# Weighted expert outputs added to the output rows by indirect transfers, one tile at a time, in a cross-attention and mixture-of-experts kernel

## The chip, the cores and the metric

The kernel runs on one core of a Trainium2 chip. The metric is the device time of one execution in microseconds (us), the median of several runs. All durations below are of one profiled execution.

## The reference

Two batches of 2048 tokens with 512 features pass a cross-attention and then a feed-forward layer with six experts, of which each token uses the best two. Cut to what matters:

```python
x = x + xattn(layernorm(x), ctx, mask, W_out)          # 16 heads, 128 keys
z = einsum('btd,ed->bte', layernorm(x), proj_w)        # router, 6 numbers a token
logits = -(6 - tanh(z / 0.3) @ anchors.T) * 0.5 / clip(routing_temp, 0.1)
topk_logits, topk_idx = top_k(logits, 2)
topk_w = softmax(topk_logits)
expert_weights = sum_k onehot(topk_idx)[k] * topk_w[k] # two non-zero gates a token
h = gelu(einsum('btd,edh->bteh', layernorm(x), w1))    # 512 -> 256
x = x + einsum('bteh,ehd,bte->btd', h, w2, expert_weights)
```

So every output row is the attention's result plus two expert rows, each times its gate.

## The kernel before

There are three stages, written out by hand for each engine with semaphores; nothing reorders them.

**Attention** (`attention_loop`), to about 310 us. It writes the attention output of each block of 512 tokens to DRAM.

**Middle** (`middle_loop`), eight blocks of 512 tokens. PE projects, DVE adds the residual (`residual`, L1140) into the SBUF tile `x2`, SP stores it to the DRAM tensor `x2_d` (`store_rows`), and ACT normalises `x2` in place. The router gives each token its two experts, the two gates and a row in the gathered tensor `xs_d`, where the tokens of an expert lie together. POOL then scatters the normalised rows of `x2` into `xs_d` by eight indirect transfers a block (L742), each of 128 rows of 512 floats (256 KB). The gates stay in SBUF in `share`, the rows of the experts' outputs in `out_row` (`rows_of_tokens`).

**Experts** (`expert_loop`). Tokens come in 74 tiles of 128 rows (`NT` = 37 for each batch, with padding rows that are zero). The work of a tile runs over a software pipeline of several steps (`tl`): SP loads it from `xs_d` (L563); PE transposes it (L1522); ACT and DVE split it into a high and a low part `xgH` and `xgL` (L930, L1275); PE multiplies by `w1` in three passes (L1533 to L1535); ACT applies gelu (L937); PE transposes (L1543) and ACT and DVE split again (L943, L1281); PE multiplies by `w2` (L1554 to L1556); DVE copies the result from PSUM to `ysb`, which has two buffers (L1288); SP stores it in order to the DRAM tensor `y_d` (L598).

**Putting together** runs beside the experts of batch 1 for batch 0 and alone at the end for batch 1. For each of the 16 tiles of 128 tokens of a batch, DVE stages the indices and gates (`stage`, L1251 and L1254), POOL gathers the two expert rows of each token from `y_d` into `yg` by two indirect transfers (`fetch_outputs`, L762), DVE multiplies each by its gate and adds it to the residual row (`add`, L1262 and L1266), and SP stores the row to the output. The residual rows of batch 0 come back through `x2c` and those of batch 1 through `x2t`. For batch 1 this is `combine_loop`; it starts when the last `y_d` store has landed.

Each engine does its instructions in order. SP issues all plain transfers, in the order in which they are written; POOL issues the indirect ones. At the start of i = 2 of the expert loop SP waits for batch 1's tables (`fill_up(1)`, L544 and L548) before it issues more loads and stores.

Of the kernel before, what the change touches and what calls it, by code (L numbers as in the profile page):

```python
# [23 lines left out]
ALU = mybir.AluOpType  # L24
# [15 lines left out]
def xattn_moe(nc, x, ctx_in, mask, w_out, proj_w, anchors, routing_temp, w1, w2, out):  # L40
# [18 lines left out]
    CPI = 2  # L59
    TAIL = 4  # L60
# [15 lines left out]
    out_rows = out.rearrange("b (n p) d -> (b n) p d", p=P)  # L76
# [8 lines left out]
    x2_d = dram("x2_d", [nblk, 4, P, emb], F32)  # L85
    xs_d = dram("xs_d", [batches * rows, emb], F32)
    x2_rows = x2_d.rearrange("n t p d -> (n t) p d")
    y_d = [dram(f"y{b}_d", [NT * P, emb], F32) for b in range(batches)]

    ctx = ExitStack()  # L90
    with ctx:
# [31 lines left out]
        zeros = sb("zeros", [P, emb])  # L123
        used = sb("used", [P, batches, blk_per_batch + 1, EXPERTS])
        place = sb("place", [P, nblk * 4, 2])
        out_row = sb("out_row", [P, nblk * 4, 2], U32)
        share = sb("share", [P, nblk * 4, 2])
# [37 lines left out]
        x2 = sb("x2", [P, 4, 4, emb])  # L165
# [27 lines left out]
        wgt = sb("wgt", [P, 4, EXPERTS])  # L193
# [4 lines left out]
        pwgt = sb("pwgt", [P, 2, 4, EXPERTS])  # L198
# [38 lines left out]
        offset = sb("offset", [P, EXPERTS])  # L237
        shift = sb("shift", [P, EXPERTS])
        bounds = sb("bounds", [P, EXPERTS])
        within = sb("within", [P, 2 * btiles, EXPERTS])  # L240
        moved = sb("moved", [P, 2 * btiles])
        assert cursor[0] <= nc.sbuf_usable_end
        cursor[0] = att_end

        xg = sb("xg", [P, 4, emb])

        sidx = sb("sidx", [P, TAIL, 2], U32)
        wst = sb("wst", [P, TAIL, 2])
        xgH = sb("xgH", [P, 2, kchunks, P], F32R)
        xgL = sb("xgL", [P, 2, kchunks, P], F32R)  # L250
# [3 lines left out]
        ysb = sb("ysb", [P, 2, emb])  # L254
        yg = sb("yg", [P, TAIL, 2, emb])
        x2c = sb("x2c", [P, CPI, emb])
        x2t = sb("x2t", [P, btiles, emb])
# [17 lines left out]
        def sems(name, n):  # L275
# [36 lines left out]
        sel_done, pl, pl_ready, used_done, place_done, share_done, scattered = (  # L312
            sem("sel_done"), sem("pl"), sem("pl_ready"), sem("used_done"), sem("place_done"), sem("share_done"),
            [sems(f"scattered{p}_", 4) for p in range(2)])
        s_zero, pad_zero, s_pos, tb, tab_done = sem("s_zero"), sems("pad_zero", batches), sem("s_pos"), sem("tb"), sem("tab_done")
        wr_in, wH_done, wL_done = sems("wr_in", 4), sem("wH_done"), sem("wL_done")
# [4 lines left out]
        y_ready, yc_done, y_out = sem("y_ready"), sem("yc_done"), sems("y_out", 2)  # L321
        sidx_done, yg_in = sems("sidx_done", TAIL), sems("yg_in", TAIL)
        x2c_in, x2t_in = sems("x2c_in", CPI), sem("x2t_in")
        half_done, cmb_done, o_out, o2_out = sems("half_done", TAIL), sems("cmb_done", TAIL), sems("o_out", CPI), sem("o2_out")

# [75 lines left out]
        C0 = -(-(NT + L_YW) // TPI)  # L401
        C1 = C0 + btiles // CPI
        LEAD = C0 - btiles // 2
        assert C1 <= n_iter - 1 and TPI * LEAD >= L_YW

        def expert_loop(eng, body):
            for i in range(LEAD):
                body(i)
            with eng.Fori(LEAD, NT // TPI) as i:
                body(i, combine=False)  # L410
            for i in range(NT // TPI, C0):
                body(i, combine=False)
            for i in range(C0, C0 + 2):
                body(i)
            with eng.Fori(C0 + 2, tiles // TPI - 1) as i:
                body(i)
            for i in range(tiles // TPI - 1, n_iter):
                body(i)


        combined = [btiles // CPI if k < CPI else 0 for k in range(TAIL)]

        def combine_loop(eng, body):

            body(0)
            with eng.Fori(1, btiles // TAIL) as j:
                body(j)
            body(btiles // TAIL)
# [7 lines left out]
        def _(sp):  # L436
# [19 lines left out]
            def load_row(n, t):  # L456
                if live(n, nblk):
                    after(sp, scattered[n % 2][t], 32 * (n // 2 - 1))
                    sp.dma_start(x2[:, n % 4, t, :], x_t[n, t, :, :]).then_inc(xr_in[n % 2], 16)
# [82 lines left out]
            def fill_up(b):  # L542

                sp.wait_ge(tab_done, 4 * (b + 1))  # L544
                sp.load(row_regs, tab_pad[0:1, b, :])
                for e in range(EXPERTS):
                    row = sp.snap(row_regs[e], min_val=0, max_val=batches * rows - P)
                    sp.dma_start(xs_d[bass.ds(row, P), :], zeros[:]).then_inc(pad_zero[b], 16)  # L548
# [16 lines left out]
            sp.wait_ge(s_zero, 1)  # L565
# [7 lines left out]
            def experts(i, combine=True):  # L573
                if isinstance(i, int) and i == 1:
                    for p in range(2):
                        sp.wait_ge(x2_out[p], 64 * nblk // 2)
                if isinstance(i, int) and i == LEAD - 1:

                    scattered_all(1)
                    fill_up(1)  # L580
                if isinstance(i, int) and i == NT // TPI:
# [3 lines left out]
                for k in range(TPI):  # L585
# [5 lines left out]
                    w, p, n = tl(i, k, L_YW)  # L591
                    if live(w, tiles):
                        sp.wait_ge(yc_done, w + 1)
                        if isinstance(w, int):
                            y = y_d[w // NT].rearrange("(t p) d -> t p d", p=P)[w % NT, :, :]
                        else:
                            y = y_d[int(combine)].rearrange("(t p) d -> t p d", p=P)[w - NT * int(combine), :, :]
                        sp.dma_start(y, ysb[:, p, :]).then_inc(y_out[p], 16)  # L598
                    if not combine and k % 2:

                        c = 2 * (i - LEAD) + k // 2
                        sp.dma_start(x2t[:, at1(c), :].squeeze(1), x2_rows[btiles + c, :, :]).then_inc(x2t_in, 16)

                    j = i - C0 - 1
                    q = k - (TPI - CPI)
                    if combine and q >= 0 and live(j, btiles // CPI):
                        sp.wait_ge(cmb_done[q], j + 1)
                        sp.dma_start(out_rows[CPI * j + q, :, :], x2c[:, q, :]).then_inc(o_out[q], 16)

                    j, q = (i - C0 - 1, 1) if k == 0 else (i - C0, 0)  # L610
                    if combine and k in (0, TPI - 1) and live(j, btiles // CPI):
                        after(sp, o_out[q], 16 * j)
                        sp.dma_start(x2c[:, q, :], x2_rows[CPI * j + q, :, :]).then_inc(x2c_in[q], 16)

            expert_loop(sp, experts)

            def put_together(j):
                for k in range(TAIL):
                    if live(j - 1, btiles // TAIL):
                        c = TAIL * (j - 1) + k  # L620
                        sp.wait_ge(cmb_done[k], combined[k] + j)
                        sp.dma_start(out_rows[btiles + c, :, :], x2t[:, at1(c), :].squeeze(1)).then_inc(o2_out, 16)

            combine_loop(sp, put_together)
            for q in range(CPI):
                sp.wait_ge(o_out[q], 16 * (btiles // CPI))
            sp.wait_ge(o2_out, 16 * btiles)
# [3 lines left out]
        def _(pool):  # L631
# [13 lines left out]
            def setup(s):  # L645
# [10 lines left out]
                if s == 2:  # L656
# [6 lines left out]
                    nc.gpsimd.memset(zeros[:], 0.0).then_inc(s_zero, 1)  # L663
# [15 lines left out]
                if s == 4:  # L679
                    pool.wait_ge(s_pos, 7 + batches)  # L680

                    nc.gpsimd.affine_select(out=earlier[:], in_=earlier[:], compare_op=ALU.is_gt, fill=0.0, base=0,
                                            pattern=[[1, P]], channel_multiplier=-1).then_inc(s_pos, 1)
            def step(i, s):
# [35 lines left out]
            def middle(i):  # L720
# [34 lines left out]
            def fetch_outputs(b, q):  # L755

                k, n = q
                pool.wait_ge(sidx_done[k], 2 * n + 2)
                after(pool, cmb_done[k], n)
                apart(pool, s_pool)  # L760
                for z in range(2):
                    nc.gpsimd.indirect_dma_start(yg[:, k, z, :], None, y_d[b],  # L762
                                                 bass.IndirectOffsetOnAxis(ap=sidx[:, k, z:z + 1], axis=0))\
                        .then_inc(yg_in[k], 16)
# [818 lines left out]
```

## Time and profile before

| | us |
|---|---|
| median of 3 runs (770.02 to 772.38) | 771.62 |
| the profiled execution's own time | 764.6 |
| its span in the trace | 762.9 |
| PE busy in the span | 627.7 (82%) |
| DVE busy | 500.0 (66%) |
| ACT busy | 356.5 (47%) |
| POOL busy | 270.8 (36%) |

The chain that ended last lies on PE for 38% of the span, on transfers for 15%, on DVE for 14% and on POOL for 8%. The clock granted to TensorE was 0.934 on the mean. A busy share is a mean over stages with different limits, so the expert stage and the end are to be read from their own stretches.

### The profile page before, as it was taken

The numbers are of one execution on the slowest core, as the hardware profiler recorded it, in microseconds if no ns is written. First come the engines' busy times: TensorE is split into PE (matmuls) and PEld (weight loads), VectorE is DVE, ScalarE is ACT, GpSimd is POOL, SyncE is SP. The second block draws the span as 40 slices with busy tenths as digits, with TensorE's granted clock in tenths as the row PEclk, the third lists the DMA queues.
The fourth block names the chain that finished last, engine by engine and source line by source line (L and its number), as shares of the span: only waits on it lengthen the run. The fifth ranks groups of instructions, "written<-read, shape, count | busy, mean of one in ns | idle before, by whom it ended". The sixth has DMA issues, their size and how long they took to land.

```text
span 762.9 us, 15465 instructions
## 1 busy us (share of the span) xinstructions
PE 627.7 (82%) x4084; PEld 494.5 (65%) x4085; DVE 500.0 (66%) x1037; ACT 356.5 (47%) x675; POOL 270.8 (36%) x393
## 2 busy tenths in 40 slices
PE   3669999999999698899996496999999999999000
PEld 2556666666655276677774395999999988888000
DVE  7457888888877644867785273555555666775565
ACT  4748877878766615564543132333333333332000
POOL 6744344334300024477777700000000321232574
PEclk9999999999999989999996598999999999999655
DMA  5799999899866359589994927655665788887687
GB/s 184 216 256 276 274 262 275 273 270 260 246 201 192 126 189 358 172 297 347 340 356 168 348 92 235 194 179 192 193 193 182 240 291 297 275 275 251 207 286 248
DMA packets 119460, 185.30 MB, mean 243 GB/s; under 512 B 11366, under 2 KB 47206, under 8 KB 119404
## 3 DMA queue, kind: packets, MB, share of 16 engines
q1 hardware_dynamic: 109164, 151.06, 61.9%
q0 software_dynamic: 10240, 33.56, 13.5%
q8 instruction: 26, 0.43, 0.2%
q14 instruction: 30, 0.25, 0.1%
HBM read 102.79 MB, written 81.26 MB: 241 GB/s over the span
## 4 chain that ended last, share of the span: by engine, by line
PE 38%; DMA 15%; DVE 14%; issue 12%; POOL 8%; ACT 7%; SPq 4%; DVEq 1%; ACTq 0%; POOLq 0%
PE ps L1429 4%; PE ps L1533 4%; PE ps L1534 4%; PE ps L1535 4%; PE ps L1372 4%; DMA y_d<-ysb 4%; PE ps L1522 3%; PE ps L1556 3%; PE ps L1554 3%; PE ps L1555 3%; POOL xs_d L742 3%; DVE nmax L1004 3%; DVE newton L1016 3%; ACT rden L861 2%; ACT lnden L858 2%
## 5 line engine op out<-in xcount | busy, mean ns | idle before, releaser
L762 POOL DMA_INDIRECT yg<-y_d,sidx x64 | 63.5, 992 | 253.5 <-DVE wst L1254 230.4
L930 ACT ACTIVATE xgH<-ps 128x512 fp32r<-128x512 f32 x74 | 44.3, 599 | 120.2 <-PE ps L1522 120.2
L1533 PE MATMUL ps<-w1H,xgH 128*128 x296 | 90.4, 305 | 2.1 <-DVE xgL L1275 2.1
L1372 PE MATMUL ps<-kss,qst 98*128 98x256 f32 x512 | 82.0, 295 | 11.7 <-DVE nmax L1004 9.0
L1004 DVE TENSOR_REDUCE nmax<-ps 128x4 f32<-128x512 f32 x128 | 83.7, 677 | 10.7 <-PE ps L1372 10.7
L1372 PEld LDWEIGHTS ps<-kss,qst 98*128 98x128 f32 x512 | 69.7, 191 | 22.7 <-DVE nmax L1004 17.3
L1535 PE MATMUL ps<-w1L,xgH 128*128 x296 | 84.3, 285 | 0.0
L1534 PE MATMUL ps<-w1H,xgL 128*128 x296 | 84.2, 285 | 0.0
L1288 DVE COPY ysb<-ps 128x512 f32<-128x512 f32 x74 | 51.1, 690 | 43.9 <-PE ps L1556 25.8
L1275 DVE TENSOR_TENSOR xgL<-ps,xgH 128x512 fp32r<-128x512 f32 x74 | 51.1, 691 | 30.7 <-ACT xgH L930 30.6
L817 ACT ACTIVATE prob<-ps 128x512 f32<-128x512 f32 x128 | 68.4, 584 | 5.5 <-PE ps L1380 5.3
L742 POOL DMA_INDIRECT xs_d<-x,place_now x64 | 63.1, 986 | 21.6 <-issue 20.1
L1554 PE MATMUL ps<-w2H,hH 128*128 x148 | 64.4, 435 | 0.0
L937 ACT ACTIVATE gel<-ps 128x256 f32<-128x256 f32 x74 | 28.5, 385 | 66.6 <-PE ps L1535 66.6
L1281 DVE TENSOR_TENSOR hL<-ps,hH 128x256 fp32r<-128x256 f32 x74 | 31.3, 422 | 43.2 <-ACT hH L943 43.2
L1522 PE MATMUL ps<-ident,xg 128*128 128x128 f32 x296 | 46.1, 279 | 16.2 <-DMA xg<-xs_d 13.8
L1533 PEld LDWEIGHTS ps<-w1H,xgH 128*128 128x128 f32 x296 | 56.8, 192 | 3.5 <-issue 3.4
L1449 PE MATMUL ps<-woH,atH 128*128 128x512 f32 x128 | 53.4, 417 | 6.9 <-DVE atL L1132 4.5
L1556 PE MATMUL ps<-w2L,hH 128*128 x148 | 58.3, 394 | 0.0
L1555 PE MATMUL ps<-w2H,hL 128*128 x148 | 58.2, 393 | 0.0
L1534 PEld LDWEIGHTS ps<-w1H,xgL 128*128 128x128 f32 x296 | 57.0, 193 | 0.0
L1535 PEld LDWEIGHTS ps<-w1L,xgH 128*128 128x128 f32 x296 | 56.7, 192 | 0.0
(181 smaller groups left out, 1408.5 us busy)
## 6 DMA issues: line engine op xcount, KB each, us to landing
xg<-xs_d SPq DMA_DIRECT2D x74, 256.0 KB, 3.0
y_d<-ysb SPq DMA_DIRECT2D x74, 256.0 KB, 2.6
qst<-qhi_d SPq DMA_DIRECT2D x64, 256.0 KB, 3.7
xin<-in_x SPq DMA_DIRECT2D x32, 256.0 KB, 4.4
qhi_d<-qth SPq DMA_DIRECT2D x32, 256.0 KB, 4.4
qlo_d<-qtl SPq DMA_DIRECT2D x32, 256.0 KB, 4.6
qst<-qlo_d SPq DMA_DIRECT2D x32, 256.0 KB, 4.4
att_d<-atT SPq DMA_DIRECT2D x32, 256.0 KB, 2.1
```

The source lines that it names most:

```text
L742: nc.gpsimd.indirect_dma_start(xs_d, bass.IndirectOffsetOnAxis(ap=place_now[:, n % 2, k, t:t + 1], axis=0), x2[:, n % 4, t, :], None).then ...
L762: nc.gpsimd.indirect_dma_start(yg[:, k, z, :], None, y_d[b], bass.IndirectOffsetOnAxis(ap=sidx[:, k, z:z + 1], axis=0))\
L817: nc.scalar.activation(prob[:, g % 2, h, :], ps[:, B_SC + h % 2, :], ACT.Exp, scale=scale)\
L1004: nc.vector.tensor_reduce(nmax[:, g % 2, t, :], ps[:, B_MX + t % 2, :].rearrange("p (h k) -> p h k", h=hpg), axis=AX.X, op=ALU.max, negate ...
L1372: last = mm(ps[:, B_MX + t % 2, o:o + 2 * keys], qst[0:R_MAX, g, h, t * P:(t + 1) * P], kss[0:R_MAX, stack, c:c + 2 * keys], start=(h % 2 ...
L1522: last = nc.tensor.transpose(ps[:, B_X + p, c * P:(c + 1) * P], xg[:, r, c * P:(c + 1) * P], ident[:])
L1533: mm(o, xgH[:, p, c, :], w1h[:, cols], start=(c == 0), stop=False)
L1534: mm(o, xgL[:, p, c, :], w1h[:, cols], start=False, stop=False)
L1535: last = mm(o, xgH[:, p, c, :], w1l[:, cols], start=False, stop=(c == kchunks - 1))
L1554: mm(o, hH[:, p, c, :], w2h[:, cols], start=(c == 0), stop=False)
L1555: mm(o, hL[:, p, c, :], w2h[:, cols], start=False, stop=False)
L1556: last = mm(o, hH[:, p, c, :], w2l[:, cols], start=False, stop=(c == halves - 1))
```

## The change

- A row of `xs_d` gets 520 floats in place of 512: behind the 512 features stand the token's six gates (`W_COL`) and its row in the output, twice, as an integer (`T_COL`). DVE writes them into `x2` in the middle stage. POOL's scatter of a block now waits for these (`meta_done`).
- The residual rows go straight to the output (`out_t`) in place of `x2_d`.
- In the expert stage DVE picks from the loaded tile the gate of the tile's expert (`pw`, `wrow`) and the token row (`tokens`, then `token_now`, four buffers). The exit from PSUM (L1196 of the changed kernel) is a multiplication by the gate. `ysb` has four buffers in place of two.
- POOL writes each tile with an indirect transfer that adds its 128 rows to those of the output in DRAM (`compute_op=ALU.add`). Before each it waits until the one before has landed (`after(pool, y_out, 16 * w)`). A padding row adds a zero row to a row of the output.
- Removed: `x2_d`, `y_d`, `share`, `out_row`, `rows_of_tokens`, `stage`, `add`, `fetch_outputs`, `x2c`, `x2t`, `combine_loop`. Before its end SP waits for the last addition.

```diff
@@ the middle stage, DVE
-                nc.vector.tensor_tensor(wgt[:], wsel[:], winv[:].unsqueeze(2).to_broadcast([P, 4, EXPERTS]), ALU.mult)\
-                  .then_inc(w_done, 1)
+                for t in range(4):
+                    after(dve, scattered[n % 2][t], 32 * (n // 2 - 1))
+                nc.vector.tensor_tensor(x2[:, n % 4, :, W_COL:W_COL + EXPERTS], wsel[:],
+                                        winv[:].unsqueeze(2).to_broadcast([P, 4, EXPERTS]), ALU.mult).then_inc(meta_done, 1)
+                nc.vector.tensor_copy(x2[:, n % 4, :, T_COL:T_COL + 2].bitcast(I32),
+                                      tokrow[:, n, :].unsqueeze(2).to_broadcast([P, 4, 2])).then_inc(meta_done, 1)
@@ the middle stage, SP and POOL
-                    sp.dma_start(x2_d[n, t, :, :], x2[:, n % 4, t, :]).then_inc(x2_out[n % 2], 16)
+                    sp.dma_start(out_t[n, t, :, :], x2[:, n % 4, t, 0:emb]).then_inc(x2_out[n % 2], 16)
...
                     pool.wait_ge(place_done, n + 1)
+                    pool.wait_ge(meta_done, 2 * n + 2)
@@ the expert stage, SP
                 after(sp, xt_ready, w - 3)
+                after(sp, tr_done, w - 3)
                 apart(sp, s_sync)
                 sp.dma_start(xg[:, p, :], xs_d[bass.ds(row, P), :]).then_inc(xg_in[p], 16)
...
-                        sp.wait_ge(yc_done, w + 1)
...
-                        sp.dma_start(y, ysb[:, p, :]).then_inc(y_out[p], 16)
@@ the expert stage, POOL
-                        fetch_outputs(0, (q, j))
+            for p in range(2):
+                pool.wait_ge(x2_out[p], 64 * nblk // 2)
+
+            def experts(i):
+                for k in range(TPI):
+                    w, p, n = tl(i, k, L_YW, YRING)
+                    if live(w, tiles):
+                        pool.wait_ge(yc_done, w + 1)
+                        pool.wait_ge(tok_done, w + 1)
+                        after(pool, y_out, 16 * w)
+                        apart(pool, s_pool)
+                        nc.gpsimd.indirect_dma_start(
+                            out_flat, bass.IndirectOffsetOnAxis(ap=token_now[:, p:p + 1], axis=0),
+                            ysb[:, p, :], None, compute_op=ALU.add).then_inc(y_out, 16)
@@ the expert stage, DVE
+                        dve.wait_ge(xg_in[q], 16 * (fetched + 1))
+                        apart(dve, s_dve)
+                        nc.vector.tensor_tensor(pw[:, p:p + 1, :], xg[:, q:q + 1, W_COL:W_COL + EXPERTS], gate[:, at1(w), :],
+                                                ALU.mult).then_inc(pw_done, 1)
+                        nc.vector.tensor_copy(tokens[:, at1(w)], xg[:, q, T_COL:T_COL + 1].bitcast(I32)).then_inc(tr_done, 1)
+                        dve.wait_ge(pw_done, w + 1)
+                        apart(dve, s_dve)
+                        nc.vector.tensor_reduce(wrow[:, at1(w)], pw[:, p:p + 1, :], axis=AX.X, op=ALU.add).then_inc(wr_done, 1)
...
+                        dve.wait_ge(tr_done, w + 1)
+                        after(dve, y_out, 16 * (w - YRING + 1))
+                        apart(dve, s_dve)
+                        nc.vector.tensor_copy(token_now[:, r:r + 1], tokens[:, at1(w)]).then_inc(tok_done, 1)
                         dve.wait_ge(y_ready, w + 1)
-                        after(dve, y_out[p], 16 * n)
-                        nc.vector.tensor_copy(ysb[:, p, :], ps[:, B_Y + p, :]).then_inc(yc_done, 1)
+                        dve.wait_ge(wr_done, w + 1)
+                        apart(dve, s_dve)
+                        nc.vector.tensor_scalar(ysb[:, r, :], ps[:, B_Y + p, :], wrow[:, at1(w)], None, ALU.mult).then_inc(yc_done, 1)
@@ the end
-            combine_loop(pool, put_together)
...
-            combine_loop(dve, put_together)
...
+            sp.wait_ge(y_out, 16 * tiles)
```

On POOL the 64 gathers of `yg` in the expert stage and behind it are replaced. First the end of POOL's program before (`yg` is the gathered expert rows, `y_d` their tensor in DRAM; the scatters x24 are the last of the middle stage):

```order
L742 DMA xs_d<-x_96,place_now 31232x512 x24
L409 UNCONDITIONAL_BRANCH
L409 REGISTER_ALU
L409 COMPARE_AND_BRANCH
L762 DMA yg<-y_d,sidx 128x512 x6
L415 UNCONDITIONAL_BRANCH
L415 ISA
L762 DMA yg<-y_d,sidx 128x512 x2
```

and now the same place, where the pieces L715 are the additions into the output:

```order
L690 DMA xs_d<-x_96,place_now 31232x520 x24
L715 DMA out_x<-ysb,token_now 4096x512 x10
L402 UNCONDITIONAL_BRANCH
L402 ISA
L326 ISA
L715 DMA out_x<-ysb,token_now 4096x512
L711 REGISTER_ALU
L326 REGISTER_ALU
```

POOL has 74 additions where it had 64 gathers. The first stands right behind the middle stage's scatters, and not two thirds into the expert stage; each has a wait of its own for the one before.

On DVE two tiles of the expert stage before, ahead of its first loop:

```order
L1275 TENSOR_TENSOR xgL<-ps,xgH 128x512
L1281 TENSOR_TENSOR hL<-ps,hH 128x256
L1288 COPY ysb<-ps 128x512
L1275 TENSOR_TENSOR xgL<-ps,xgH 128x512
L1281 TENSOR_TENSOR hL<-ps,hH 128x256
L1288 COPY ysb<-ps 128x512
```

and one tile and the beginning of the next now:

```order
L1170 TENSOR_TENSOR pw<-xg,gate 128x6
L1172 COPY tokens<-xg 128x1
L1175 TENSOR_REDUCE wrow<-pw 128x1
L1177 TENSOR_TENSOR xgL<-ps,xgH 128x512
L1183 TENSOR_TENSOR hL<-ps,hH 128x256
L1192 CAST token_now<-tokens 128x1
L1196 TENSOR_SCALAR ysb<-ps,wrow 128x512
L1170 TENSOR_TENSOR pw<-xg,gate 128x6
L1172 COPY tokens<-xg 128x1
```

Each tile has four small instructions more on DVE. `token_now` (L1192) waits for the addition of four tiles before, and behind it on DVE stand the exit from PSUM and the next tile's split.

## Rows read from the trace of the kernel before

**Rows 1.** Stretches: busy us of each engine, granted clock, DMA share, GB/s.
```profile
core 0: us, PE busy (x) PEld busy (x) DVE busy (x) ACT busy (x) POOL busy (x), PEclk, DMA share, GB/s
0.00:40.00 40.00, 19.43 (x112) 16.93 (x114) 23.95 (x50) 22.37 (x35) 26.51 (x60) 1.00 0.68 204
...
380.00:400.00 20.00, 19.15 (x112) 15.26 (x111) 17.46 (x55) 10.88 (x18) 15.36 (x17) 1.00 0.92 357
...
500.00:550.00 50.00, 50.00 (x349) 45.60 (x348) 26.10 (x44) 18.23 (x43) 0.00 (x0) 1.00 0.60 192
...
650.00:706.00 56.00, 53.75 (x352) 46.90 (x351) 37.00 (x77) 17.97 (x44) 15.16 (x16) 1.00 0.80 265
706.00:763.00 57.00, 0.33 (x2) 0.00 (x0) 32.27 (x70) 0.00 (x0) 33.04 (x32) 0.53 0.77 246
```

**Rows 2.** Chain that ended last, 30 tiles apart: start, us, what.
```profile
500.23 0.44 PE ps L1522 x4
...
604.33 0.44 PE ps L1522 x4
```

**Rows 3.** Timeline, DVE, first exit from PSUM.
```profile
442.96 0.69 DVE L1288 COPY ysb<-ps 128x512 f32<-128x512 f32 x1 [0.40 <-PE ps L1556]
```

**Rows 4.** Chain around the tables of batch 1.
```profile
455.44 1.26 SPq L545
...
462.99 3.23 DMA y_d<-ysb
466.31 0.69 DVE ysb L1288
```

**Rows 5.** Chain at the last store and the first gathers of the end.
```profile
708.95 2.06 DMA y_d<-ysb
711.04 0.76 issue
711.79 0.32 POOL yg L762
...
713.05 3.49 DMA yg<-y_d,sidx
716.91 0.76 DVE x2t L1262
```

**Rows 6.** Tile place_now, 385 to 400 us: the scatters, issue durations (ns) and landing.
```profile
L742 POOL DMA_INDIRECT xs_d<-x,place_now x8: 963/965/1072, 390.6 to 399.6; - x8
...
DMA to landing us min/median/max: 2.7/2.9/3.3
```

**Rows 7.** Tile yg, 711 to 713 us: a gather with nothing beside it.
```profile
L762 POOL DMA_INDIRECT yg<-y_d,sidx x1: 947/947/947, 711.8 to 711.8; - x1
...
DMA to landing us min/median/max: 3.2/3.2/3.2
```

**Rows 8.** Tile xg, 500 to 550 us: the loads.
```profile
L563 SPq DMA_DIRECT2D xg<-xs_d x15: 339/340/345, 500.3 to 547.6; - x15
...
DMA to landing us min/median/max: 2.5/2.8/3.1
```

**Rows 9.** Tile ysb, 500 to 550 us: the stores.
```profile
L598 SPq DMA_DIRECT2D y_d<-ysb x15: 349/350/350, 501.2 to 549.8; - x15
...
DMA to landing us min/median/max: 2.0/2.1/2.8
```

**Rows 10.** Transfers of the whole run: count, median us to landing.
```profile
xs_d<-x,place_now POOLq DMA_INDIRECT x64, 5.1
yg<-y_d,sidx POOLq DMA_INDIRECT x64, 5.0
```

**Rows 11.** Waits, 480 to 590 us: us in total, times, longest.
```profile
DVE hL L1281 <- ACT hH L943: 25.4, 32, 0.8
DVE ysb L1288 <- PE ps L1556: 17.1, 32, 0.6
DVE xgL L1275 <- ACT xgH L930: 10.7, 32, 0.4
```

**Rows 12.** Groups by line, 436 to 706 us: a small copy on DVE.
```profile
L1254 DVE COPY wst<-share 128x2 f32<-128x2 f32 x8 | 1.3, 169 | 0.4
```

More of the change, by code:

```diff
@@ L75, in xattn_moe @@
     x_t = x.rearrange("b (n t p) d -> (b n) t p d", t=4, p=P)
-    out_rows = out.rearrange("b (n p) d -> (b n) p d", p=P)
+    out_t = out.rearrange("b (n t p) d -> (b n) t p d", t=4, p=P)
+    out_flat = out.rearrange("b s d -> (b s) d")
+    assert batches == 2
     def dram(name, shape, dt):
@@ L84, in xattn_moe @@
     att_d = dram("att_d", [nblk, kchunks, P, 4 * P], F32)
[L85 to L88, printed above, removed]
+    xs_d = dram("xs_d", [batches * rows, XW], F32)
     ctx = ExitStack()
@@ L122, in xattn_moe @@
         thr = sb("thr", [P, EXPERTS, EXPERTS])
-        zeros = sb("zeros", [P, emb])
+        fill = sb("fill", [P, batches, XW])
+        tokrow = sb("tokrow", [P, nblk, 4], I32)
+        gate = sb("gate", [P, tiles, EXPERTS])
         used = sb("used", [P, batches, blk_per_batch + 1, EXPERTS])
-        place = sb("place", [P, nblk * 4, 2])
-        out_row = sb("out_row", [P, nblk * 4, 2], U32)
-        share = sb("share", [P, nblk * 4, 2])
+        place = sb("place", [P, 2, 4])
         tab_row = sb("tab_row", [P, tiles + TPI], I32)
@@ L236, in xattn_moe @@
         trow = sb("trow", [P, NT])
[L237 to L241, printed above, removed]
         assert cursor[0] <= nc.sbuf_usable_end
         cursor[0] = att_end
-        xg = sb("xg", [P, 4, emb])
-        sidx = sb("sidx", [P, TAIL, 2], U32)
-        wst = sb("wst", [P, TAIL, 2])
+        xg = sb("xg", [P, 4, XW])
         xgH = sb("xgH", [P, 2, kchunks, P], F32R)
+        pw = sb("pw", [P, 2, EXPERTS])
+        wrow = sb("wrow", [P, tiles])
+        tokens = sb("tokens", [P, tiles], I32)
+        token_now = sb("token_now", [P, YRING], U32)
+        assert cursor[0] <= att_end + size_of([P, 2, kchunks, blk])
+        cursor[0] = mid_base
         xgL = sb("xgL", [P, 2, kchunks, P], F32R)
@@ L397, in at1 @@
             return slice(v, v + 1) if isinstance(v, int) else bass.ds(v, 1)
[L401 to L404, printed above, removed]
+        HEAD = 4
+        assert TPI * HEAD >= L_YW and HEAD < NT // TPI
         def expert_loop(eng, body):
-            for i in range(LEAD):
+            for i in range(HEAD):
                 body(i)
[L409 to L413, printed above, removed]
+            with eng.Fori(HEAD, tiles // TPI) as i:
                 body(i)
-            with eng.Fori(C0 + 2, tiles // TPI - 1) as i:
+            for i in range(tiles // TPI, n_iter):
                 body(i)
[L417 to L428, printed above, removed]
         N_SETUP_LOADS = 4
@@ L571, in _ @@
                 load_rows(row[k], k, k)
[L573 to L577, printed above, removed]
+            def experts(i):
+                if isinstance(i, int) and i == 2:
                     scattered_all(1)
                     fill_up(1)
-                if isinstance(i, int) and i == NT // TPI:
+                if isinstance(i, int) and i == HEAD - 1:
                     sp.wait_ge(pad_zero[1], 16 * EXPERTS)
@@ L589, in experts @@
                         load_rows(row[k], w, p)
-                    w, p, n = tl(i, k, L_YW)
-                    if live(w, tiles):
-                        sp.wait_ge(yc_done, w + 1)
[L594 to L597, printed above, removed]
-                        sp.dma_start(y, ysb[:, p, :]).then_inc(y_out[p], 16)
[L599 to L613, printed above, removed]
-            expert_loop(sp, experts)
[L617 to L627, printed above, removed]
+            expert_loop(sp, experts)
+            for p in range(2):
+                sp.wait_ge(x2_out[p], 64 * nblk // 2)
+            sp.wait_ge(y_out, 16 * tiles)
         @block.gpsimd
@@ L753, in _, with experts @@
             middle_loop(pool, middle)
[L755 to L764, printed above, removed]
-            def experts(i, combine=True):
-                for k in range(TPI):
-                    j, q = (i - C0 - 1, 1) if k == 0 else (i - C0, 0)
-                    if combine and k in (0, TPI - 1) and live(j, btiles // CPI):
-                        if isinstance(j, int) and j == 0 and q == 0:
-                            for p in range(2):
-                                pool.wait_ge(y_out[p], 16 * ((NT + 1 - p) // 2))
-                        fetch_outputs(0, (q, j))
-            expert_loop(pool, experts)
-            for p in range(2):
-                pool.wait_ge(y_out[p], 16 * ((tiles + 1 - p) // 2))
-            def put_together(j):
-                for k in range(TAIL):
-                    if live(j, btiles // TAIL):
-                        fetch_outputs(1, (k, combined[k] + j))
-            combine_loop(pool, put_together)
+            for p in range(2):
+                pool.wait_ge(x2_out[p], 64 * nblk // 2)
+            def experts(i):
+                for k in range(TPI):
+                    w, p, n = tl(i, k, L_YW, YRING)
[7 more added lines that the diff above has]
+                            ysb[:, p, :], None, compute_op=ALU.add).then_inc(y_out, 16)
+            expert_loop(pool, experts)
         @block.scalar
@@ L1113, in places @@
                                               ALU.mult), n, 5)
[L1114 to L1115 removed]
+                nc.vector.tensor_reduce(place[:], pslot[:], axis=AX.X, op=ALU.add).then_inc(slot_done, 1)
                 dve.wait_ge(slot_done, n + 1)
```

139 lines of the change are left out of this document (41 added, 98 removed).

## The prediction

> **What bounds the kernel now.** I read the stretches first. In the steady part of the expert stage PE is busy for 50.00 of 50.00 us at clock 1.00, DVE for 26.10, and the transfers take 0.60 of their engines' time [rows 1]. PE bounds it, and the reader is to see in the chain what a tile costs: its transposes stand at 500.23 and, 30 tiles on, at 604.33, so 3.47 us a tile [rows 2]. From 706 to 763 us PE is idle, and POOL (33.04 us) and DVE (32.27 us) put batch 1 together [rows 1]: 57 us behind the last tile. Between 650 and 706 PE has lost little (53.75 of 56.00). One more place is lost: SP waits for tables, then fills up, and the store of a finished tile goes out at 462.99, so that the next exit from PSUM is at 466.31 [rows 4].
>
> The profiled execution took 764.6 us for a span of 762.9, so 1.7 us lie around the span. The median of the runs is 7.0 us above it. I work out a span, and add 1.7 and 7.0.
>
> **The change part by part.**
>
> *The end goes.* 32 gathers, 32 multiply-adds and 16 stores of batch 1 run alone from 706 to 763 us, and what stands in their place is one last addition. Worth up to 57 us less one landing, if PE stays the bound.
>
> *The putting together of batch 0 goes.* It lies beside PE's work, which kept 53.75 of 56 us. Worth 2 us, again only if PE stays the bound. So do SP's stores to `y_d` and the way in which they held the exits from PSUM around 456 to 466 us, at most 10 us [rows 4].
>
> *The middle stage.* Two small DVE instructions come and two go in each block, and `x2_d`'s stores become stores to the output, of the same size. A scattered row grows by 8 floats of 512, 1.6%; with the transfers at 0.92 of their time at 380 to 400 us [rows 1], 64 scatters of about 1 us of engine time each (below) cost 1 us in all. At the other bound, if the 32 odd bytes were a piece of their own, it would be some us more. I take 0, since POOL's issue time of 0.96 us [rows 6] and PE's work cover it; if that cover is gone, 1 to 5 us.
>
> *DVE in the expert stage.* Four small instructions a tile, at 0.17 us each by the nearest row [rows 12], are 0.7 us. In 32 tiles DVE waited 25.4 + 17.1 + 10.7 = 53.2 us [rows 11], 1.7 us a tile. So they fit, and I cost them at 0. Were the cover gone, it would be 74 x 0.7 = 52 us.
>
> *One addition a tile, one at a time.* This is the term that decides. A transfer is issued, lands, POOL wakes and issues the next. A period is landing plus wake. If the period is over 3.47 us, POOL's chain and not PE sets the pace: after four tiles `token_now` makes DVE wait, behind it stand the exit from PSUM and the next split, and PE waits for both.
>
> The wake: the last store to `y_d` landed at 711.01, and POOL began its next transfer at 711.79, after 0.76 us of "issue" [rows 5]. I take 0.76.
>
> The landing of an addition is in no row. The nearest rows:
> - A plain scatter of the same 128 rows of 2 KB lands 2.7 us (the least) to 2.9 us (the median) after its issue starts, its 0.96 us of issue included [rows 6]. That is the lower bound: an addition that hides the reading of the old row wholly. 2.7 + 0.76 = 3.46 us a tile, as fast as PE.
> - The upper bound in quiet is a gather and then a scatter, one wholly behind the other: 3.2 [rows 7] + 2.7 = 5.9 us, a period of 6.66. With other transfers in the queue both have medians of 5.0 and 5.1 [rows 10], in all 10.1, a period of 10.9; this is the far end.
> - In between: the old rows must come from DRAM before anything is written. A gather, which reads DRAM, lands 0.5 us later than a scatter, which reads SBUF (3.2 against 2.7); a load 0.5 us later than a store (2.5 against 2.0 at the least) [rows 8, 9]. And the second source is a second transfer's work on the engines: 0.60 of 50 us for 15 loads and 15 stores [rows 1, 8, 9] is 1.0 us of all 16 engines for each 256 KB. So 2.7 + 0.5 + 1.0 = 4.2 us.
>
> I take 4.2, near the middle of 2.7 and 5.9, since both additions to 2.7 come from pairs of rows of this stage. The period is 4.2 + 0.76, rounded to 5.0 us, for register work ahead of each issue. The queue is as quiet as there, since the stores to `y_d` are gone and one load a tile is left.
>
> The trace cannot show what an add inside a transfer costs. The Trainium skill ("Collectives: The Full Stack", The bandwidth ceiling) says that the add itself costs no cycles and the operation is slower because it has two source reads, which halves the rate. By that alone the landing would be 3.7 and the time about 782 us.
>
> The sum: the first exit from PSUM ends at 442.96 + 0.69 [rows 3], and the first addition starts 0.76 later, at 444.4. 73 periods of 5.0 are 365 us, the last landing 4.2. Span 444.4 + 365 + 4.2 = 813.6; with 1.7 it is 815.3, and with 7.0 **822 us**, 6.6% slower. From the first exit to the end the kernel before needs 319 us; the break-even period is (762.9 - 444.4 - 3.5) / 73 = 4.32 us, a landing of 3.56.
>
> All gains above are hidden: the end, the stores and the loss at 456 to 466 us lie beside a chain that starts with the first tile and never runs dry. At 5.0 us a tile the fifth tile is wanted at 464 us, when PE, even if held up as now, has it nearly done.
>
> *PE's clock.* PE would work 3.47 of 5.0 us, 69%. From 0 to 40 us it was busy for 19.43 of 40 us with a granted clock of 1.00, which is 2.4 GHz [rows 1]. So it stays; and were it lower, POOL's chain would not wait for it unless a tile took over 5 us.
>
> **The rivals.**
>
> *The reading of the old row is nearly free* (the other side). The engine fetches the old row and the new one side by side, and only the write counts, as in a plain scatter: landing 2.9 [rows 6], period 3.66, span 444.4 + 267.2 + 2.9 = 714.5, time 723 us. If the second source costs its bytes at the highest rate seen, 357 GB/s [rows 1], which is 0.73 us, then landing 3.43, period 4.19, span 753.7, time 762 us. It decides at a landing of 3.56 us, below which the kernel gets faster. For it: a landing is mostly latency, and two latencies can overlap. Against it: the write cannot start before the DRAM read, and a DRAM read costs 0.5 us more than SBUF in two pairs of rows. The Trainium skill has a rule that points this way ("DMA: Bandwidth & Descriptors", Anatomy of one DMA): about 2.0 us fixed, mostly the receipt of the write, plus bytes over 436 GB/s. The trace's quiet scatter (2.7) agrees with it for a plain transfer; with twice the bytes it would add 0.6 us, and the time would be about 753 us. Chance 0.17.
>
> *Read, then write, with nothing shared.* Landing 5.9, period 6.66, span 444.4 + 486.2 + 5.9 = 936.5, time 945 us. For it: rows of 2 KB may be taken one after another within an engine, and POOL has more descriptors to write, so that its issue could grow past 0.96 us. Against it: scatters are pipelined now, eight in a row at 1.27 us apart. Chance with all that is beyond a landing of 5.4: 0.17. The far end, landing 10.1, gives 1256 us; 0.03 of the 0.17.
>
> *The change does not serialise.* If the wait for the one before did not bind, since each landing were over before the next tile, PE would stay the bound; this is the 723 us case again, and has no chance of its own.
>
> **How the numbers follow.** Forecast, landing 3.6 to 5.4 (periods 4.4 to 6.2): times from 778 to 911 us, chance 0.63. The faster rival 0.17, the slower one 0.17, and 0.03 for a period within 0.03 us of break-even. 0.3% is about what a measurement of this kernel can tell from no change. So faster 0.17, same 0.03, slower 0.80. The predicted time is 822. The range for 8 in 10 goes down to 745, which leaves about 0.1 of the faster rival out, and up to 940, which leaves about 0.1 of the slower one out.
>
> **What would show it.** Right: the additions start about 5.0 us apart, evenly, from 444 us to the end; landing 4.2; POOL idle before each "until DMA out_x"; DVE's `token_now` waits for the addition; PE busy about 0.7 with a clock of 1.00. Wrong: additions 3.5 us apart with PE at 100% (faster rival), POOL issues well over 1 us or landings of 6 us (slower rival), DVE busy with no waits (then the small instructions bind), or a first addition much later than 444 us.

## The result, and the profile after

The median of 10 runs is 888.1 us (882.5 to 889.6), against 769.5 us for the kernel before in as many runs: a ratio of 1.153 (95% interval 1.150 to 1.156). The change makes the kernel 15.3% slower. The profiled execution took 887.4 us for a span of 885.6. The ratios here and below leave out runs in a slower state of the chip (of all runs one, of the plain scatters), so they are not always the quotient of two medians.

The time stands where the prediction put it, in one chain of additions. This is the page of the changed kernel: the shares of the chain that ended last (by engine, then by line), and from the costliest groups POOL's additions and DVE's copy of the token rows (count, busy us, mean ns, idle before and its releaser).

```profile
DMA 42%; PE 16%; issue 16%; DVE 10%; ACT 6%; POOL 5%; SPq 1%; POOLq 1%; DVEq 1%; ACTq 0%
DMA out_x<-ysb,token_now 37%; PE ps L1314 4%; PE ps L1257 3%; DVE nmax L939 2%; DVE newton L951 2%; ACT rden L796 2%; ACT lnden L793 2%; POOL xs_d L690 2%; PE ps L1334 1%; DVE atT L962 1%; PE ps L1336 1%; PE ps L1335 1%; DMA atL<-att_d 1%; 
...
L715 POOL DMA_INDIRECT out_x<-ysb,token_now x74 | 114.9, 1553 | 323.9 <-DVE token_now L1192 218.5
...
L1192 DVE CAST token_now<-tokens 128x1 uint32 (+1 forms) x74 | 11.3, 153 | 235.0 <-DMA out_x<-ysb,token_now 209.3
```

Transfers had 15% of the chain before, and have 42% now; 37% of the span is one kind, the additions to the output. DVE waits for them at `token_now`. Where POOL's idle time is put down to `token_now`, that instruction had itself waited for the landing for which POOL waited.

The chain of waits from 594 to 620 us (start, us, what) answers to [rows 2], where PE's transposes were 3.47 us apart:

```profile
594.31 5.10 DMA out_x<-ysb,token_now
599.45 1.18 issue
...
600.86 5.23 DMA out_x<-ysb,token_now
606.13 0.53 issue
...
606.88 5.14 DMA out_x<-ysb,token_now
612.06 0.52 issue
...
612.81 5.06 DMA out_x<-ysb,token_now
```

The reader is to see that PE is not in it. A landing of 5.1 us and 0.8 us, once 1.45, until POOL's next issue are all there is to a period. From the first addition at 441.04 to the last at 877.27 there are 73 periods with a mean of 5.98 us. Two early periods are long, 8.41 and 6.77 us, with landings of 7.5 and 5.9 us while the transfers' share was 0.94 and 0.84.

The additions themselves, in the answer on the tile `token_now` between 550 and 640 us (durations in ns, landings in us), to be held against the plain scatters and the gather [rows 6, 7]:

```profile
L715 POOL DMA_INDIRECT out_x<-ysb,token_now x15: 1550/1550/1568, 552.5 to 636.4; - x15
...
DMA to landing us min/median/max: 5.0/5.1/5.4
```

And two stretches, in the steady part and at the end (columns as in [rows 1]):

```profile
500.00:550.00 50.00, 36.11 (x206) 30.88 (x204) 17.28 (x56) 10.38 (x25) 12.40 (x8) 0.90 0.46 89
850.00:885.00 35.00, 1.98 (x6) 1.02 (x4) 1.81 (x4) 0.00 (x0) 8.27 (x6) 0.50 0.36 45
```

PE is busy for 36 of 50 us where it was busy for 50 [rows 1], and DVE for 17 of 50, with its additional instructions. Neither binds. The transfers take 0.46 of their engines' time, so their rate does not bind either. What is left is that only one addition is on its way; the experiments test this.

### The profile page after: what moved, and what is told of

It reads as the page before. It is cut to its first block, busy times and chain, and to the rows that moved or that the text cites. A ratio compares the mean times of both kernels' runs of the same rounds, so it can differ in the third digit from the quotient of the medians.

```text
span 885.6 us, 15879 instructions
## 1 busy us (share of the span) xinstructions
PE 678.6 (77%) x4084; PEld 526.4 (59%) x4085; DVE 473.0 (53%) x1183; ACT 357.4 (40%) x675; POOL 321.7 (36%) x406
## 4 chain that ended last, share of the span: by engine, by line
DMA 42%; PE 16%; issue 16%; DVE 10%; ACT 6%; POOL 5%; SPq 1%; POOLq 1%; DVEq 1%; ACTq 0%
DMA out_x<-ysb,token_now 37%; PE ps L1314 4%; PE ps L1257 3%; DVE nmax L939 2%; DVE newton L951 2%; ACT rden L796 2%; ACT lnden L793 2%; POOL xs_d L690 2%; PE ps L1334 1%; DVE atT L962 1%; PE ps L1336 1%; PE ps L1335 1%; DMA atL<-att_d 1%; DMA xin<-in_x 1%; DMA qst<-qlo_d 1%
## 5 line engine op out<-in xcount | busy, mean ns | idle before, releaser
L715 POOL DMA_INDIRECT out_x<-ysb,token_now x74 | 114.9, 1553 | 323.9 <-DVE token_now L1192 218.5
L1418 PE MATMUL ps<-w1H,xgH 128*128 x296 | 97.7, 330 | 104.6 <-DVE xgL L1177 104.6
L1192 DVE CAST token_now<-tokens 128x1 uint32 (+1 forms) x74 | 11.3, 153 | 235.0 <-DMA out_x<-ysb,token_now 209.3
L1420 PE MATMUL ps<-w1L,xgH 128*128 x296 | 91.9, 311 | 0.0
L1419 PE MATMUL ps<-w1H,xgL 128*128 x296 | 91.3, 308 | 0.0
L1439 PE MATMUL ps<-w2H,hH 128*128 x148 | 72.0, 486 | 4.0 <-DVE hL L1183 4.0
L1420 PEld LDWEIGHTS ps<-w1L,xgH 128*128 128x128 f32 x296 | 64.3, 217 | 0.0
L1419 PEld LDWEIGHTS ps<-w1H,xgL 128*128 128x128 f32 x296 | 63.4, 214 | 0.0
L1196 DVE TENSOR_SCALAR ysb<-ps,wrow 128x512 f32<-128x512 f32 x74 | 55.5, 751 | 8.3 <-PE ps L1441 3.6
L1336 PE MATMUL ps<-woH,atL 128*128 128x512 f32 x128 | 51.4, 402 | 0.0
```

Source lines behind the costliest of these rows:

```text
L715: nc.gpsimd.indirect_dma_start(out_flat, bass.IndirectOffsetOnAxis(ap=token_now[:, p:p + 1], axis=0), ysb[:, p, :], None, compute_op=ALU.a ...
L1418: mm(o, xgH[:, p, c, :], w1h[:, cols], start=(c == 0), stop=False)
L1419: mm(o, xgL[:, p, c, :], w1h[:, cols], start=False, stop=False)
L1420: last = mm(o, xgH[:, p, c, :], w1l[:, cols], start=False, stop=(c == kchunks - 1))
L1439: mm(o, hH[:, p, c, :], w2h[:, cols], start=(c == 0), stop=False)
```

## The experiments

**Plain scatters in place of the additions.**

```diff
-                            ysb[:, p, :], None, compute_op=ALU.add).then_inc(y_out, 16)
+                            ysb[:, p, :], None).then_inc(y_out, 16)
```

> The changed kernel with plain indirect scatters in place of the additions, still one at a time (it leaves out the adding: a later tile overwrites a row). Theory A (the chain of landings sets the pace, and the add is what makes a landing long): issue back to 0.96 us from 1.55, landing 2.9 to 3.3 in place of 5.1, period 3.7 to 4.1, time 725 to 755 us. Theory B (the waits of DVE and PE on each other, or the four small instructions, set the pace, not the landing): the period stays near 5.9 and the time near 888 us.

The median of four runs is 725.0 us (718.0 to 728.9; 721.5 without the slowest), a ratio of 0.937 (0.932 to 0.942) to the kernel before. On the tile `token_now`, 550 to 640 us:

```profile
L715 POOL DMA_INDIRECT out_x<-ysb,token_now x25: 958/958/968, 550.8 to 638.1; - x25
...
DMA to landing us min/median/max: 2.7/2.7/3.7
```

With the same waits, the same four instructions on DVE and the same order, 163 us are gone by the one operation: theory B falls. The issue is back at 0.96 us and the landing at 2.7, and from 500 to 550 us PE is busy all the time:

```profile
500.00:550.00 50.00, 50.00 (x349) 45.55 (x348) 31.56 (x103) 17.91 (x44) 13.42 (x14) 1.00 0.46 153
```

From about 620 to 680 us the profiled execution, of 728.5 us, had periods of 3.8 to 4.8 us and, from 625 on, landings of 3.0 to 3.7; why is not settled.

**Two chains of additions, to two tensors.**

```diff
+    out2_d = dram("out2_d", [batches * seq, emb], F32)
...
-                        after(pool, y_out, 16 * w)
+                        _, h, m = tl(i, k, L_YW)
+                        after(pool, y_out[h], 16 * m)
...
-                            out_flat, bass.IndirectOffsetOnAxis(ap=token_now[:, p:p + 1], axis=0),
-                            ysb[:, p, :], None, compute_op=ALU.add).then_inc(y_out, 16)
+                            (out_flat, out2_d)[h], bass.IndirectOffsetOnAxis(ap=token_now[:, p:p + 1], axis=0),
+                            ysb[:, p, :], None, compute_op=ALU.add).then_inc(y_out[h], 16)
```

> The additions of the changed kernel go in turn to two tensors, each with its own chain, so that two may be in flight (half of the expert outputs end in a tensor that is never added to the output). Theory A (one at a time is the cost): PE is the bound again, 3.5 us a tile, time 715 to 730 us, landings 5 to 6 us. Theory C (the additions are bound by what the DMA engines or POOL can do, not by latency): landings grow to 9 or 10 us, the pace stays near 5.9 us a tile, time near 888 us.

(DVE's wait for a free buffer and SP's last wait are split between the two chains in the same way.)

It took 713.7 us, a ratio of 0.929 (0.924 to 0.934). The same answer, 550 to 640 us:

```profile
L718 POOL DMA_INDIRECT out_d<-ysb,token_now x13: 1550/1550/1551, 550.3 to 633.9; - x13
L718 POOL DMA_INDIRECT out_x<-ysb,token_now x13: 1550/1550/1552, 553.8 to 637.4; - x13
...
DMA to landing us min/median/max: 4.9/5.1/5.4
```

and the stretch from 500 to 550 us:

```profile
500.00:550.00 50.00, 50.00 (x348) 45.55 (x348) 31.53 (x103) 18.18 (x43) 21.74 (x14) 1.00 0.89 150
```

All 74 additions are there, each with the same issue and landing, 26 of them in 90 us and not 15. So theory C falls as well, and theory A stands: a landing of 5.1 us costs nothing when the next addition doesn't wait for it. The DMA share of 0.89 shows how near the engines are to the other limit.

**Waiting only where rows can collide.** A token is in two tiles of different experts, never in two of one expert. DVE makes a table from the experts of the tiles, and POOL takes its second wait from it; two semaphores take turns.

```diff
+                link(nc.vector.tensor_tensor(tsel[:, 1:NT, 0], texp[:, 1:NT], texp[:, 0:NT - 1], ALU.not_equal))
+                link(nc.vector.scalar_tensor_tensor(tsel[:, 1:NT, 0], trow[:, 1:NT], used[:, b, blk_per_batch, EXPERTS - 1:EXPERTS],
+                                                    tsel[:, 1:NT, 0], ALU.is_ge, ALU.max))
+                nc.vector.scalar_tensor_tensor(tab_dep[:, b * NT + 1:(b + 1) * NT], tsel[:, 1:NT, 0], 16.0,
+                                               dep0[:, b * NT + 1:(b + 1) * NT], ALU.mult, ALU.add).then_inc(dep_done, 1)
...
-                        after(pool, y_out, 16 * w)
+                        _, h, m = tl(i, k, L_YW)
+                        after(pool, y_out[h], 16 * m)
+                        if isinstance(w, int) and w < 4:
+                            after(pool, y_out[1 - h], 16 * ((w + 1) // 2))
+                        else:
+                            pool.wait_ge(y_out[1 - h], smax(pool.snap(dep_regs[k]), 16))
```

> The additions all go to the output, but POOL waits for the one before only where both tiles can touch the same row (another expert, or padding), by a table that DVE makes; else for the one before that. Two tiles of one expert share no token. Theory A: as with two tensors, but 10 or so of 74 tiles still wait (and the first four), each costing up to 2.5 us if the four buffers don't hide it: 715 to 745 us, faster than the kernel before. Theory C: near 888 us.

It took 728.6 us, a ratio of 0.948 (0.944 to 0.952): faster than the kernel before by 5.2%, with the additions going where they should. It was 14.9 us behind the version with two tensors.

**Three in flight inside an expert.** The same with four semaphores, two tables (against the tile before and the one before that), and an unconditional wait for the third before.

```diff
-                        after(pool, y_out, 16 * w)
+                        for d in range(1, 5):
+                            _, h, m = tl(i, k, L_YW + d, YRING)
+                            if d > 2 or isinstance(w, int) and w < 4:
+                                after(pool, y_out[h], 16 * (m + 1))
+                            else:
+                                pool.wait_ge(y_out[h], smax(pool.snap(dep_regs[d - 1][k]), 16))
```

> As the version with a depth by expert, but up to three additions in flight inside an expert. With two in flight a run of n tiles of one expert takes about 5.9 us for each pair, which is hardly less than PE's 3.47 a tile, so each wait between experts shows. With three it is about 2.6 us a tile. If these waits are what lies between that version (728.6 us) and two tensors (713.7 us): 715 to 722 us. If the landing grows with three in flight (over 7 us), no better than 728 us.

It took 717.6 us, a ratio of 0.936 (0.931 to 0.941) to the kernel before on its chip. POOL's timeline from 477 us shows issues 1.9 us apart where an expert allows it (start, us):

```profile
477.95 1.55 POOL L734 DMA_INDIRECT out_x<-ysb,token_now  x1 [5.78 <-DVE token_now L1222]
479.81 1.55 POOL L734 DMA_INDIRECT out_x<-ysb,token_now  x1 [0.30 <-issue]
481.67 1.55 POOL L734 DMA_INDIRECT out_x<-ysb,token_now  x1 [0.30 <-issue]
```

while the landing, in the answer on the tile from 550 to 640 us, hardly grows:

```profile
DMA to landing us min/median/max: 4.7/5.3/6.9
```

This is the fastest version that adds all outputs to the output rows, 6.4% faster than the kernel before. Its ratio to the kernel before is 0.936, against 0.948 with two in flight and 0.929 with two tensors, so it wins back about 1.2 of 1.9 points. From 550 to 600 us PE is busy for 48.03 us, for 45.28 with two in flight and for 50.00 with two tensors. That fits the expectation that the waits between experts are the loss and that three in flight make up for one sooner. The waits themselves are still there, and no run takes them out alone.

**Half the columns.** What is a landing of 5.1 us made of? The next five kernels take the chain as it is and change one thing in the transfer.

```diff
-                            out_flat, bass.IndirectOffsetOnAxis(ap=token_now[:, p:p + 1], axis=0),
-                            ysb[:, p, :], None, compute_op=ALU.add).then_inc(y_out, 16)
+                            half_d, bass.IndirectOffsetOnAxis(ap=token_now[:, p:p + 1], axis=0),
+                            ysb[:, p, 0:emb // 2], None, compute_op=ALU.add).then_inc(y_out, 16)
```

> Each addition takes the first 256 of 512 columns of its rows, into a tensor of that width (it leaves out the residual and the other half): half the bytes, the same number of rows and descriptors. If the bytes of the second source cost as I took them (1.0 us for 256 KB, with as much for the first), the landing falls by about 1.0 us, from 5.1 to 4.1, and the issue stays 1.55 us: period 4.9, time about 810 us. If latency and descriptors are all, it stays at 5.1 and the time near 885 us.

829.3 us in one run. On the tile, 550 to 640 us:

```profile
L716 POOL DMA_INDIRECT half_d<-ysb,token_now x17: 1550/1550/1568, 552.3 to 637.0; - x17
...
DMA to landing us min/median/max: 3.8/4.5/4.8
```

The issue didn't move and the landing fell by 0.6 us, not by the 1.0 I had put down for it. Bytes are a part, and neither expectation holds wholly.

**Half the rows.**

```diff
-                            out_flat, bass.IndirectOffsetOnAxis(ap=token_now[:, p:p + 1], axis=0),
-                            ysb[:, p, :], None, compute_op=ALU.add).then_inc(y_out, 16)
+                            out_flat, bass.IndirectOffsetOnAxis(ap=token_now[0:P // 2, p:p + 1], axis=0),
+                            ysb[0:P // 2, p, :], None, compute_op=ALU.add).then_inc(y_out, 16)
```

> Each addition takes 64 of the 128 rows, whole (it leaves out half of the tokens' expert outputs): half the bytes and half the rows. The half-width addition landed in 4.45 us with the issue at 1.55. If the issue time is the writing of one descriptor for each row and source, it falls towards 1.0 us, and the landing to about 4.45 - 0.5 = 3.9 us or less, time about 790 us. If the issue time is fixed, landing 4.4 and time near 828 us.

833.0 us in one run:

```profile
L715 POOL DMA_INDIRECT out_x<-ysb,token_now x17: 1398/1402/1403, 553.3 to 638.0; - x17
...
DMA to landing us min/median/max: 4.3/4.5/4.7
```

Half as many rows took only 0.15 us off the issue. Twice that, 0.30 of 1.55 us, is an estimate of what goes by the row; the rest is fixed. This is close to the second expectation (a fixed issue, landing 4.4, 828 us) and far from the first. How the 0.59 us by which an addition's issue is longer than a plain scatter's divides between rows and a fixed part is not shown, as no plain scatter of 64 rows was run. The landing is that of the half-width addition.

**An addition with no indices.**

```diff
-                        nc.gpsimd.indirect_dma_start(
-                            out_flat, bass.IndirectOffsetOnAxis(ap=token_now[:, p:p + 1], axis=0),
-                            ysb[:, p, :], None, compute_op=ALU.add).then_inc(y_out, 16)
+                        nc.gpsimd.dma_start(add_d[at1(w), :, :].rearrange("t p d -> (t p) d"), ysb[:, p, :],
+                                            accum_op=ALU.add).then_inc(y_out, 16)
```

> Each addition goes to a block of 128 rows of its own, with no indices, from the same engine and still one at a time (it leaves out the output). If the second source is what makes the landing long, it stays 4.8 to 5.1 us and the time near 885 us. If the indices and the scattered rows cost, the landing falls to 3.5 or 4 us, the time to 770 to 810 us.

809.0 us in one run. On the tile `ysb`, 550 to 640 us:

```profile
L716 POOL DMA_DIRECT2D add_d<-ysb x19: 863/863/882, 549.5 to 637.9; - x19
...
DMA to landing us min/median/max: 3.9/4.1/4.7
```

The landing lies between the two expectations, the time at the upper end of the second. Going without indices takes 1.0 us off the addition's landing and 0.69 off its issue (1.55 against 0.86). Three things change at once here: no indices, rows that lie one behind the other in place of scattered ones, and another tensor. What is said of indices below stands for all three.

**A plain store with no indices.** The last kernel's addition becomes a store:

```diff
-                        nc.gpsimd.dma_start(add_d[at1(w), :, :].rearrange("t p d -> (t p) d"), ysb[:, p, :],
-                                            accum_op=ALU.add).then_inc(y_out, 16)
+                        nc.gpsimd.dma_start(add_d[at1(w), :, :].rearrange("t p d -> (t p) d"), ysb[:, p, :]).then_inc(y_out, 16)
```

> As the direct addition, but a plain store to the block of 128 rows, from POOL, one at a time (it leaves out the output and the adding). It closes the square of add or plain with indices or none: plain with indices lands in 2.7 us, add with indices in 5.1, add without in 4.1. If the add costs the same with and without indices but for the descriptors (0.6 us of issue), it lands in about 2.3 us (4.1 - 1.8); if what the indices cost is paid twice by the add, 2.6 us or more. The time is that of a PE-bound kernel, 710 to 725 us.

708.9 us in one run:

```profile
L716 POOL DMA_DIRECT2D add_d<-ysb x26: 539/539/551, 551.1 to 638.4; - x26
...
DMA to landing us min/median/max: 2.3/2.7/3.3
```

This closes a square of landings: plain 2.7 with indices and 2.7 without, addition 5.1 with and 4.1 without. A plain transfer doesn't pay for its indices in the landing, though its issue is 0.42 us longer with them; an addition does. Of the 2.4 us between addition and plain scatter, 1.4 are there without indices too.

**A plain scatter of half the columns.** The kernel with half the columns, without its add:

```diff
-                            ysb[:, p, 0:emb // 2], None, compute_op=ALU.add).then_inc(y_out, 16)
+                            ysb[:, p, 0:emb // 2], None).then_inc(y_out, 16)
```

> Plain scatter of 256 of 512 columns, no addition (it leaves out the adding and half the columns). The half-width addition saved 0.65 us of the landing. If the bytes of both sources count alike, half of the bytes save about 0.3 us here: landing 2.4 us, issue 0.96. If a plain transfer is latency alone, 2.7 us. In both cases PE binds in batch 0 and the time is 715 to 730 us.

709.6 us in one run:

```profile
L716 POOL DMA_INDIRECT half_d<-ysb,token_now x26: 958/958/967, 550.4 to 637.5; - x26
...
DMA to landing us min/median/max: 2.4/2.6/2.9
```

Half of the bytes save 0.1 us in a plain scatter and 0.6 us in an addition.

**Where the time lies inside a landing.** The traces also hold the packets of POOL's queue (q0). First the addition that starts at 594.31 us, from 597.20 to its landing at 599.41, then the plain scatter that starts at 599.62, from 601.12 to 602.30 (packets, MB, share of 16 engines):

```profile
q0 software_dynamic: 144, 0.26, 69.2%
q0 software_dynamic: 80, 0.26, 54.4%
```

Between the start of the issue and these stretches q0 has no packet. Over all that start from 550 to 640 us the medians are, in us from the start of the issue:

| | issue ends | first packet starts | last packet ends | landing |
|---|---|---|---|---|
| addition | 1.55 | 2.8 | 4.8 | 5.1 |
| addition, half the columns | 1.55 | 2.9 | 4.2 | 4.5 |
| addition, half the rows | 1.40 | 3.0 | 4.1 | 4.5 |
| addition, no indices | 0.86 | 1.4 | 3.8 | 4.1 |
| plain scatter | 0.96 | 1.5 | 2.3 | 2.7 |
| plain scatter, half the columns | 0.96 | 1.6 | 2.3 | 2.6 |
| plain store, no indices | 0.54 | 1.3 | 2.4 | 2.7 |

No packet starts before the issue has ended, so a longer issue of the scattered kind lies wholly in the landing. An addition's packets take 2.0 us where a plain scatter's take 0.8. And from the end of the issue to the first packet an addition with indices takes 1.2 us, where one without takes 0.6, as a plain scatter does.

## Why the prediction was right or wrong

The direction, the chain that makes it, and its start were right; the size was not. I forecast 822 us, 6.6% slower, and it is 888.1 us, 15.3% slower: inside the range, but more than twice the change that I named.

**Its sum, term by term.** The first addition was put at 444.4 us and started at 441.0 (-3.4 us). 73 periods of 5.0 us were 5.98 us each (+71). From the last addition's start to the end of the span it is 8.3 us and not 4.2 (+4.1), since some 3.6 us of end come behind a landing of 4.7. Together this is the 72 us between the span forecast and the one measured. What lies beyond the span came out 6 us less: the runs' median is 0.7 us above the profiled one, where I had added 7.0. The chain was to start with the first tile and never run dry, and so it was: the fifth tile left PSUM at 455.4 us, and its addition started at 467.76. But the queue was not as quiet at the beginning as I had said, and the two long periods are in the mean.

**The step that failed** is the landing of an addition, "2.7 + 0.5 + 1.0 = 4.2 us", which measured 5.1. The experiments show most of what it lacked:

- *The issue.* I kept the plain scatter's issue of 0.96 us inside the 2.7. It was 1.55 us, 0.59 more, the landing counts from its start, and no packet starts before its end. I named a longer issue only for the slower rival. It is mostly not a matter of rows: with 64 of them it is still 1.40 us.
- *The bytes of the second source.* I took 1.0 us. Halving the columns saves 0.6 us with the add and 0.1 without, so the add makes half of the bytes dearer by 0.5; if the other half costs the same, which no run shows, that is 1.0 us in all. The packets of an addition take 1.2 us longer than a plain scatter's. Both are near the term.
- *The read of DRAM before the write.* I took 0.5 us. What is left of the 2.4 us between a plain scatter and an addition, after 0.59 and 1.0, is 0.8 us. That it is this read is not shown. Of it, 0.6 to 0.7 us lie between the end of the issue and the first packet, and there the addition without indices, which must read the old rows too, takes no longer than a plain scatter. What the engine or the queue does in that time stays open.

So about two thirds of the missing 0.9 us are the issue, which the sum left as it was, and one third is what stands under the last point. The term left out was the one on the issuing engine.

**The wake** of 0.76 us was read well: 5.98 less a landing of 5.1 is 0.9 on the mean, and 0.8 in most periods; the 0.04 that I had rounded up for register work was too little.

**The costs put at nothing** were nothing. The plain-scatter kernel has the same four small instructions a tile, and PE is busy in 50.00 of 50 us. The middle stage with its longer rows wasn't slower either: the first exit from PSUM was at 439.4 us against 442.96 [rows 3]. The gains that I called hidden are real: the two-tensor version shows them, 713.7 us, 7% below the kernel before.

**PE's clock** did not stay at 1.00. It was 0.90 from 500 to 550 us with PE busy for 36 of 50 us; this is a mean of a stretch, between the levels of 1.2 and 2.4 GHz. I had argued from a stretch in which PE was busy for less and the clock was 1.00 [rows 1]. That row did not carry the conclusion. It didn't touch the time, as PE works 36.11 of 50 us, 4.3 us of each 5.98.

**The rivals.** That an addition costs little more than a plain scatter is refuted by 5.1 against 2.7 us. The rule that pointed that way is in the Trainium skill ("DMA: Bandwidth & Descriptors", Anatomy of one DMA): a fixed part of about 2.0 us and bytes over 436 GB/s. By it a plain scatter of 256 KB is estimated at 2.6 us, and it took 2.7; with twice the bytes for the addition it is 3.2, and it took 5.1. The Trainium skill ("Collectives: The Full Stack", The bandwidth ceiling) says of ReduceScatter that the two source reads and not the add make it slow. This agrees with the direction of the half-width runs; the 3.7 us worked out from it leaves out the longer issue and the time before the first packet. Read and write wholly one behind the other, 5.9 us, was too much by 0.8, and so nearer to the truth than my 4.2 was. I chose the middle of 2.7 and 5.9 because the rows gave a price for each thing I had named; what I had not named stood in the upper half. The slower rival's own sign, "POOL issues well over 1 us", came true, though not its cause of reads and writes with nothing shared.

## What to carry to other kernels

A transfer whose completion the next one waits for costs landing plus wake for each, whatever the engines' shares say; set that sum against the time of a tile before building on it. An operation that the trace doesn't hold can be dearer in more than its bytes, as here: leave room for a longer issue on the engine that starts it. And ask which pairs of transfers can touch the same rows: a wait only for those turned the slowest version here (888 us) into one faster than the kernel before (718 us).

## What the runs showed that I had not expected

- An addition's issue on POOL is 1.55 us for 128 rows and 1.40 for 64; a plain scatter's is 0.96 for 128 rows of either width. Without indices an addition takes 0.86 and a plain store 0.54.
- Indices, with the scattered rows that go with them, cost an addition 1.0 us of landing (5.1 against 4.1) and a plain transfer none (2.7 and 2.7).
- Additions in flight together hardly slow each other: median landings of 5.1 us with one and two in flight and 5.3 with up to three (at most 6.9).
- The landings of the last additions, with no loads beside them, are a little shorter: 4.5 to 4.9 us from 850 us on.
